# Five block products on GpSimd, and layer 0 and the end of layer 1 in another order

### Which function is being tuned?

```python
xn = layernorm(x)
s = rope_attention(xn, wq, wk, wv, wo)                # one head, 1024 keys
g = silu(fp4_ffn(xn, w_gate, w_up, w_down))            # width 352, inner width
x = x + s * g
xn = layernorm(x)
s = fast_weight_attention(xn, w_qkvb, w_o, ln_g, ln_b) # 16 heads of 64; the scan runs over the 2 sequences
g = silu(moe(xn, Wr, br, W1, b1, W2, b2))              # 4 experts of 512, top 2
x = x + s * g

def fp4_quant_dequant(x):                              # of xn, w_gate, w_up, w_down and the hidden rows
    xb = x.reshape(shape[:-1] + (shape[-1] // 16, 16))
    scale = maximum(max(abs(xb)) / 6.0, 1e-12)
    xn = xb / scale
    q = GRID[searchsorted(MID, abs(xn))] * sign(xn) * scale
```

### Which lines change?

Five block products of the quantizations (xn by its scale, the gate and up weights by inverse and scale, the down weights by inverse and scale) move from VectorE to GpSimd. The lists of VectorE, ScalarE and TensorE in layer 0 are put in another order: the second pair of key rotations stands behind the rounding of the gate and up weights, the scores are issued as cosine and sine parts, the row maxima and exponentials of sequence 1 stand earlier, and the rounding and scaling of both sequences' hidden rows stand back to back, ahead of the gates of sequence 0. ScalarE takes the size of the down weights ahead of its copies of the gate and up weights, before as after. In layer 1 the sum over the features of group 0 stands behind the last features, the ranking of the experts ahead of it, GpSimd's products run in the order 0, 2, 1, 3, and the transposes, copies and output matmuls of the heads run in halves, some of them between the last expert matmuls. The smaller moves in the first 16 us, in the last coefficients and in the last gates are left out below.

```diff
+            def by_block(q, part, a, n):
+                return gp.tensor_tensor(a.rearrange("p (n k) -> p n k", k=BLK), a.rearrange("p (n k) -> p n k", k=BLK),
+                                        q[part][:, 0:n].unsqueeze(2).broadcast_to([P, n, BLK]), ALU.mult)
+
+            pool.wait_ge(x_rounded, 1)
+            by_block(q_x, 1, xq[:, :], SEQS * D // BLK).then_inc(xq_ready, 1)
             pool.wait_ge(q_prod, 1)
             gp.tensor_tensor(QR[:, 0, :, :], QP[:, 0, 0, :, :], QP[:, 0, 1, :, :], ALU.add).then_inc(qr_ready, 1)
+            pool.wait_ge(w_inverse, 1)
+            by_block(q_w, 3, WGU_ALL[:, :], 2 * 3 * D // BLK).then_inc(w_scaled, 1)
             pool.wait_ge(q_prod, 3)
             gp.tensor_tensor(QR[:, 1, :, :], QP[:, 1, 0, :, :], QP[:, 1, 1, :, :], ALU.subtract).then_inc(qr_ready, 1)
+            pool.wait_ge(w_rounded, 1)
+            by_block(q_w, 1, WGU_ALL[:, :], 2 * 3 * D // BLK).then_inc(wgu_quant, 1)
+            pool.wait_ge(d_inverse, 1)
+            by_block(q_d, 3, WD[:, :], FF0 // BLK).then_inc(d_scaled, 1)
+            pool.wait_ge(d_rounded, 1)
+            by_block(q_d, 1, WD[:, :], FF0 // BLK).then_inc(wd_quant, 1)
...
             product(0, 0, 1)
+            product(2, 2, 3)
             product(1, 1, 2)
             product(3, 1, 3)
-            product(2, 2, 3)
...
-            normalise(1)
+            normalise(1, 0, 1)
             act.wait_ge(x_scaled, 1)
             size(q_x, xq[:, :], 0, SEQS * D).then_inc(x_sized, 1)
-            copy_xnT(1)
-            normalise(2)
-            copy_xnT(2)
-            normalise(3)
-            copy_xnT(3)
+            normalise(1, 1, 4)
             act.wait_ge(wvo_done, 1)
             sc.activation(WVO[:, :], YY[:, 896:1024], ACT.Copy).then_inc(wvo_ready, 1)
-            size_weights()
+            normalise(2, 0, 4)
+            copy_xnT(1)
+            copy_xnT(2)
+            normalise(3, 0, 4)
             act.wait_ge(xqT_done, 1)
             sc.activation(xqT[:, :, :].rearrange("p t k -> p (t k)"), YY[:, 512:768], ACT.Copy).then_inc(xqT_copied, 1)
+            copy_xnT(3)
+            size_weights()
...
+            gate(1)
+            exp_scores(1, 0)
             size_hidden(0)
-            gate(1)
+            exp_scores(1, 1)
             copy_pT(0)
             copy_pT1(0)
             act.wait_ge(wdT_done, 1)
             sc.activation(WDT[:, 0:2, :].rearrange("p c d -> p (c d)"), YY[:, D:3 * D], ACT.Copy).then_inc(wdT_copied, 1)
             sc.activation(WDT[0:96, 2, :], YY[0:96, 3 * D:4 * D], ACT.Copy).then_inc(wdT_copied, 1)
-            exp_scores(1, 0)
-            exp_scores(1, 1)
+            copy_pT(1)
+            size_hidden(1)
             copy_hidden(0)
             copy_at(0)
-            size_hidden(1)
+            copy_pT1(1)
             tanh_down(0)
-            copy_pT(1)
-            copy_pT1(1)
+            copy_hidden(1)
             copy_at(1)
+            tanh_down(1)
             copy_x1T(0)
-            copy_hidden(1)
-            tanh_down(1)
 
 
             def relu(n):
@@ -427,9 +444,9 @@
                 sc.activation(EX[:, n, :], EX[:, n, :], ACT.Exp, scale=-1.0).then_inc(qk_exp, 1)
 
             relu(0)
+            copy_x1T(1)
...
-            wgu, bw, ew = WGU_ALL[:, :], slice(0, 2 * 3 * D // BLK), slice(0, 2 * 3 * D)
-            dve.wait_ge(wgu_in, 16)
-            kw = mark(block_max(q_w, wgu, bw))
-            need(k)
-            times(q_x, 1, a, a, b).then_inc(xq_ready, 1)
-            need(kw)
-            kw = mark(block_scale(q_w, bw))
             cosine(0)
-            need(kw)
-            kw = mark(block_inverse(q_w, bw))
+            dve.wait_ge(wd_in, 16)
+            kd = mark(block_max(q_d, wd, bd))
+            cosine(1)
             sine(0)
-            need(kw)
-            times(q_w, 3, wgu, wgu, bw).then_inc(w_scaled, 1)
-            cosine(1)
             sine(1)
-            bd = slice(0, FF0 // BLK)
-            dve.wait_ge(wd_in, 16)
-            kd = mark(block_max(q_d, WD[:, :], bd))
             dve.wait_ge(w_sized, 1)
             kw = mark(rounded(q_w, wgu, ew))
             need(kd)
             kd = mark(block_scale(q_d, bd))
             need(kw)
-            kw = mark(rounded(q_w, wgu, ew))
+            rounded(q_w, wgu, ew).then_inc(w_rounded, 1)
+            cosine(2)
+            cosine(3)
             need(kd)
-            kd = mark(block_inverse(q_d, bd))
-            need(kw)
-            times(q_w, 1, wgu, wgu, bw).then_inc(wgu_quant, 1)
-            need(kd)
-            times(q_d, 3, WD[:, :], WD[:, :], bd).then_inc(d_scaled, 1)
-            cosine(2)
+            block_inverse(q_d, bd).then_inc(d_inverse, 1)
             sine(2)
-            cosine(3)
-            dve.wait_ge(d_sized, 1)
-            kd = mark(rounded(q_d, WD[:, :], slice(0, FF0)))
             sine(3)
-            need(kd)
-            kd = mark(rounded(q_d, WD[:, :], slice(0, FF0)))
 
             def half_max(t, h):
                 dve.wait_ge(scores_done, ((1, 3), (2, 4))[t][h])
@@ -632,8 +643,13 @@
                 v.tensor_scalar(nmax[:, t:t + 1], smax[:, t, 0:1], smax[:, t, 1:2], -SCALE0, ALU.max, ALU.mult).then_inc(nmax_ready, 1)
 
             half_max(0, 0)
+            half_max(1, 0)
+            dve.wait_ge(d_sized, 1)
+            kd = mark(rounded(q_d, wd, ed))
+            km = half_max(0, 1)
             need(kd)
-            times(q_d, 1, WD[:, :], WD[:, :], bd).then_inc(wd_quant, 1)
+            rounded(q_d, wd, ed).then_inc(d_rounded, 1)
+            row_max(0, km)
...
-            ks = silu(0)
-            km = half_max(0, 1)
+            need(silu(0))
+            times_up(0)
+            dve.wait_ge(h_read, 1)
+            need(mark(block_max(q_h, sg[:, 0, :], b[0])))
+            k0 = half_scales(0)
+            km = half_max(1, 1)
+            need(k0)
+            k0 = mark(half_inverse(0))
+            row_max(1, km)
+            need(k0)
+            times(q_h, 3, sg[:, 0, :], sg[:, 0, :], b[0]).then_inc(h_scaled, 1)
+            ks = silu(1)
+            dve.wait_ge(p_ready, 2)
+            kr = mark(v.tensor_tensor(rall[:, 0:1], rsum[:, 0, 0:1], rsum[:, 0, 1:2], ALU.add))
             need(ks)
-            times_up(0)
-            row_max(0, km)
-            dve.wait_ge(h_read, 1)
-            link(block_max(q_h, sg[:, 0, :], b[0]))
-            k0 = half_scales(0)
-            need(k0)
-            link(half_inverse(0))
-            times(q_h, 3, sg[:, 0, :], sg[:, 0, :], b[0]).then_inc(h_scaled, 1)
-            km = half_max(1, 0)
+            times_up(1)
             dve.wait_ge(h_sized, 1)
             k0 = mark(rounded(q_h, sg[:, 0, :], e[0]))
-            km = half_max(1, 1)
+            dve.wait_ge(h_read, 2)
+            k1 = mark(block_max(q_h, sg[:, 1, :], b[1]))
             need(k0)
             k0 = mark(rounded(q_h, sg[:, 0, :], e[0]))
-            row_max(1, km)
+            need(k1)
+            k1 = half_scales(1)
+            need(k1)
+            k1 = mark(half_inverse(1))
             need(k0)
             times(q_h, 1, sg[:, 0, :], sg[:, 0, :], b[0]).then_inc(hq_ready, 1)
-            need(silu(1))
-            times_up(1)
-            dve.wait_ge(h_read, 2)
-            link(block_max(q_h, sg[:, 1, :], b[1]))
-            k1 = half_scales(1)
-            dve.wait_ge(p_ready, 2)
-            kr = mark(v.tensor_tensor(rall[:, 0:1], rsum[:, 0, 0:1], rsum[:, 0, 1:2], ALU.add))
-            need(k1)
-            k1 = mark(half_inverse(1))
-            need(kr)
-            kr = mark(v.reciprocal(rinv[:, 0:1], rall[:, 0:1]))
             need(k1)
             times(q_h, 3, sg[:, 1, :], sg[:, 1, :], b[1]).then_inc(h_scaled, 1)
+            need(kr)
+            k0 = mark(v.reciprocal(rinv[:, 0:1], rall[:, 0:1]))
+            dve.wait_ge(p_ready, 4)
+            kr = mark(v.tensor_tensor(rall[:, 1:2], rsum[:, 1, 0:1], rsum[:, 1, 1:2], ALU.add))
+            need(kr)
+            kr = mark(v.reciprocal(rinv[:, 1:2], rall[:, 1:2]))
             dve.wait_ge(h_sized, 2)
-            k1 = mark(rounded(q_h, sg[:, 1, :], e[1]))
+            need(mark(rounded(q_h, sg[:, 1, :], e[1])))
+            need(mark(rounded(q_h, sg[:, 1, :], e[1])))
+            times(q_h, 1, sg[:, 1, :], sg[:, 1, :], b[1]).then_inc(hq_ready, 1)
...
             features(0)
-            s0 = sum_features(0)
             features(1)
             s1 = sum_features(1)
             dve.wait_ge(small_done, 1)
@@ -764,80 +779,77 @@
             dve.wait_ge(rows_in, 16)
             v.scalar_tensor_tensor(nlg[:, :, :], SM[:, :, HEADS:SMALL], -1.0, ROWS[:, 2 * D:].unsqueeze(1).broadcast_to([P, SEQS, EXPERTS]),
                                    ALU.mult, ALU.subtract).then_inc(logits_read, 1)
+            features(2)
             dve.wait_ge(logits_read, 1)
             v.tensor_reduce(nlmax[:, :], nlg[:, :, :], axis=X_AX, op=ALU.min).then_inc(logits_ready, 1)
-            features(2)
-
-
-            full = [P, SEQS, EXPERTS, EXPERTS]
```

(198 more changed lines are left out.)

75 lines of the change are left out of this document (32 added, 43 removed).

### What does the profiler show before the change?

How to read it: one execution, slowest core, us unless ns; L and a number is a source line. 1 busy time by engine, 2 the same in 40 slices (tenths; PEclk the granted TensorE clock), 3 DMA queues, 4 the chain that set the end, 5 groups by cost and what they waited for, 6 DMA issues and landing times.

```text
span 82.5 us, 1070 instructions; the slowest of 8 cores (79.1 to 82.5 us)
## 1 busy us (share of the span) xinstructions
PE 68.0 (82%) x337; PEld 47.6 (58%) x337; DVE 64.6 (78%) x190; ACT 41.7 (51%) x90; POOL 18.8 (23%) x25
## 2 busy tenths in 40 slices
PE   2991057998999799996879999996999999999800
PEld 2990036652445344784766543443699998999800
DVE  0002999899999999999672569967999999997970
ACT  0610059379712323995813497799955546156000
POOL 4000454670000000000040020468995000000130
PEclk9999955589999999999999999999999999999999
DMA  0799999999999500000000000000000000000011
GB/s 1 100 110 354 402 369 278 304 262 236 362 329 303 185 4 0 8 4 0 0 0 0 0 0 0 0 0 0 0 8 0 0 0 0 0 4 0 0 32 32
DMA packets 3485, 7.60 MB, mean 92 GB/s; under 512 B 404, under 2 KB 920, under 8 KB 3352
## 3 DMA queue, kind: packets, MB, share of 16 engines
q1 hardware_dynamic: 2776, 6.10, 25.9%
q10 hardware_dynamic: 704, 1.44, 5.1%
HBM read 7.41 MB, written 0.13 MB: 91 GB/s over the span
## 4 chain that ended last, share of the span: by engine, by line
PE 49%; DVE 21%; ACT 13%; DMA 8%; issue 3%; POOL 2%; POOLq 1%; DVEq 0%
PE R L1098 9%; DMA X<-in_x 8%; PE HH L1088 6%; PE R L1039 4%; PE R L929 4%; ACT XN_ROPE L427 3%; ACT XNT L447 3%; PE HH L940 2%; ACT XN_ROPE L423 2%; PE R L963 2%; DVE smax L628 2%; PE R L934 2%; PE HH L1039 2%; PE R L964 2%; PE YY L1039 2%
## 5 line engine op out<-in xcount | busy, mean ns | idle before, releaser
L285 POOL TENSOR_TENSOR PRT<-KCS 128x1024 f32<-128x1024 f32 x4 | 9.4, 2354 | 5.0 <-DVE KCS L744 5.0
L1098 PEld LDWEIGHTS R<-W,hT 128*128 128x128 f32 x64 | 8.9, 191 | 1.0 <-ACT hT L454 0.4
L486 DVE BATCH_NORM_STATS2 st<-X 128x6 f32<-128x128 f32 x16 | 3.5, 277 | 7.7 <-DMA X<-in_x 7.7
L1098 PE MATMUL R<-W,hT 128*128 128x128 f32 x64 | 9.4, 278 | 0.0
L315 ACT ACTIVATE XN_ROPE<-X,nmr,rstd 128x128 f32<-128x128 f32 x14 | 5.8, 482 | 6.3 <-DVE nmr L504 6.3
L454 ACT ACTIVATE hT<-HH,B 128x256 f32<-128x256 f32 x14 | 6.2, 477 | 4.4 <-PE HH L1088 2.5
L1088 PE MATMUL HH<-x1T,W 128*128 128x256 f32 x28 | 8.2, 387 | 0.2 <-DVE KCS L744 0.2
L929 PE MATMUL R<-ident,XN_ROPE 128*128 128x128 f32 x16 | 4.3, 370 | 4.8 <-DVE XN_ROPE L507 4.5
L280 POOL TENSOR_TENSOR rstd<-ve,minus_half 128x1 f32<-128x1 f32 x2 | 1.4, 702 | 29.1 <-DVE ve L711 29.1
L1039 PE MATMUL R<-WB,x1T 128*128 128x512 f32 x16 | 7.6, 598 | 0.0
L929 PEld LDWEIGHTS R<-ident,XN_ROPE 128*128 128x128 f32 x16 | 2.6, 176 | 7.3 <-DVE XN_ROPE L507 4.9
(11 more groups left out here) (224 smaller groups left out, 153.6 us busy)
## 6 DMA issues: line engine op xcount, KB each, us to landing
WB<-in_w_qkvb SPq DMA_DIRECT2D x1, 1546.0 KB, 17.0
W<-in_w SPq DMA_DIRECT2D x1, 1024.0 KB, 20.0
X<-in_x SPq DMA_DIRECT2D x2, 256.0 KB, 7.4
X<-in_x ACTq DMA_DIRECT2D x2, 256.0 KB, 7.6
XN_ROPE<-in_rope SPq DMA_DIRECT2D x1, 512.0 KB, 11.9
XN_ROPE<-in_rope ACTq DMA_DIRECT2D x1, 512.0 KB, 12.1
WO<-in_w_o SPq DMA_DIRECT2D x1, 512.0 KB, 18.5
WGU<-in_w_gate_up SPq DMA_DIRECT2D x1, 384.0 KB, 9.4
```

Source lines behind the costliest of these rows:

```text
L285: gp.tensor_tensor(PD[:, n, :], F[:, f0, :], F[:, f1, :], ALU.mult).then_inc(prod_ready, 1)
L1098: last = mm(y, hT[:, f % 8, t * P:(t + 1) * P], W2[:, f, :], start=f == ex * FT, stop=f == (ex + 1) * FT - 1)
```

### What were the times without the change?

| | |
|---|---|
| median of 2 runs | 84.15 us (83.91 to 84.39) |
| the profiled execution's own time | 84.26 us |
| span of its slowest core | 82.5 us (cores 79.1 to 82.5) |
| busy PE / DVE / ACT / POOL over the span | 68.0 / 64.6 / 41.7 / 18.8 us |

### What did the forecast say?

The prediction took VectorE to bound layer 0. From 84.15 us it took 1.4 for earlier last features, added 0.6 given back on VectorE and took 0.4 for split outputs: about 82.9 us, range 81.3 to 84.5.

### What happened to the run time?

The edit saved 2.5% of the run time.

The changed kernel takes 82.25 us (median of 11 runs) against 84.47 us (10 runs) for the kernel before beside it. The ratio is 0.9752, interval 0.9704 to 0.9799: 2.1 us less. On another chip, beside the last of the experiments, it was 0.9622 (0.9562 to 0.9682), so one kernel's ratio differs by over a per cent between chips. Medians are over all executions, while ratios leave out those in which one die ran slower. Forecast were 82.9 us and 1.25 us less than before.

The account below looks back on a forecast made before the run.

Parts of the forecast that it names:

- VectorE bounds layer 0: Layer 0: VectorE busy 15.81 of the 16 us up to 31 us; the five products take it about 3.2 us.
- The products on GpSimd bring the weights no earlier: Layer 0 weight chain: product ends near 26.4 us against 25.7 before; gate matmuls start about 1 us later.
- The row maximum of sequence 0 near 30 instead of 32.3 us: Layer 0, VectorE: the row maximum of sequence 0 was expected near 30 us instead of 32.3.
- the length of the hidden rows' list: Layer 0: second sequence's hidden rows ready near 41 us, not 43.7; x1 rows 0.6 later (sequence 0), 2 earlier (sequence 1).
- the mis-sized term of the sum: Layer 1: the last features end near 56.2 us instead of 57.6, a gain of 1.4 us.
- ScalarE's eight passes in one line: ScalarE, layer 1: eight passes of about 1.05 us run without a gap from about 46.3 to 54.9 us.
- 0.6 us given back on VectorE: Layer 1, before the last tanh: feature group 0's sum adds 1.2 us, less 0.6 of ranking moved ahead.
- 0.4 gained by the outputs in halves: End of layer 1: the split outputs give perhaps 0.4 us.
- The strongest way to the other side: GpSimd's broadcast products take twice the estimate, gate matmuls slip 3 us more, VectorE waits for the gates' tanh: about 85.9 us.

Follow-up runs that it names:

- the last of the experiments: On the third chip, the changed kernel with the two score matmuls put back (84.24 us, 0.9942) and with layer 1's order of before again (82.09 us, 0.9674).

### Why was the prediction right in direction and too small?

**The main cause.** VectorE's list sets the time of layer 0, and it needs three things at once: the five products off it, the two score matmuls of sequence 0's second half ahead of the gate matmuls in TensorE's list, and the hidden rows of both sequences back to back, with the second down projection ahead of layer 1's matmuls. Each of the three, put back alone in the changed kernel, takes most of the gain away. In one execution some cores are 1.4 us and more behind others before the down weights are sized, so cores of like pace are compared here, counted from their own first x rows: cores 0, 2 and 5 of the kernel before and 0, 1, 3 and 7 of the changed one. Such a core ends at 73.3 us in the kernel before and at 71.4 in the changed one. It ends at 73.2 to 73.4 us with the products back on VectorE, at 73.6 to 73.7 with the two score matmuls back behind the gate matmuls (VectorE then waits 2.65 us in one place), and at 73.1 to 73.3 with the hidden rows as before (VectorE then waits 2.5 us for the second down tanh). The ratios agree, each difference with 0.6 to 1.1 us of uncertainty. The two score matmuls put back took the ratio from 0.9622 to 0.9942 on one chip: 2.7 of 3.2 us. On another chip a kernel that differs from the changed one only in layer 1's order had 0.9635, the one with the products back 0.9887 and the one with the hidden rows as before 0.9812: 2.1 and 1.5 us. And the five products alone, moved in the kernel before, made it slower (ratio 1.0055, 1.0019 to 1.0091). VectorE then waited 2.8 us, most of it for the size of the down weights, the tanh of the gates and scores that TensorE had behind the gate matmuls. Since each part is needed for most of the gain, the parts do not add up.

**VectorE bounds layer 0: right, but not by its busy time alone.** It was busy 15.81 of 16 us. Yet 3.3 us less of work gained nothing until the matmuls that its list waits for had moved too.

**The products on GpSimd bring the weights no earlier: right, sizes a little high.** I took 1.8 and 0.9 us from the 2.35 us of a 1024-column product; they took 1.50 and 0.79. The size of the down weights was to begin about 1.1 us later and the gate matmuls to start about 1 us later. Between cores of like pace both are 1.2 us later (17.06 to 18.22 and 18.43 to 19.64 us). The two slowest cores, laid side by side as they stand, show only 0.4 us for both, because that of the kernel before is of the slower pace. ScalarE's old place for that size, ahead of the gate copies, costs little here: the size ends at 27.05 and TensorE's transposes of the weights only at 27.25.

**The row maximum of sequence 0 near 30 instead of 32.3 us: right.** It ended at 29.51 us. Between cores of like pace it moved by 2.05 us, where 2.3 were forecast. The forecast took it from VectorE's room alone; it also needs the early scores, since with the products alone moved the maximum started at 32.75 us, and at 32.12 in the kernel before.

**The step that failed: the length of the hidden rows' list.** From the row maximum near 30 us to the second sequence's hidden rows near 41 the forecast left 11 us, close to the 11.4 us of the kernel before. It took 9.3 us (29.51 to 38.84): from the first gate step to the end of the last hidden product it is 9.0 us, and VectorE is idle for some 0.2 us of it. So the x1 rows of sequence 0, which stand behind these rows, came not 0.6 us later but 0.7 us earlier between cores of like pace, and those of sequence 1 3.5 us earlier and not 2. This is the mis-sized term of the sum: the last features were to start 1.4 us earlier and start 2.3 us earlier between cores of like pace (3.1 between the slowest ones). These 0.9 us are about the gap between the 1.25 us forecast and the 2.0 to 2.1 us measured.

**ScalarE's eight passes in one line: right.** Its third relu started at 52.06 after a wait of 1.13 us, and now starts at 48.68 with none. The eight passes take 8.7 us, from 44.58 to 53.26, with one other wait of 0.28 us.

**0.6 us given back on VectorE, 0.4 gained by the outputs in halves: the sum came out, in part by luck.** Between cores of like pace the lead shrinks from 2.3 us at the last features to 1.7 at the last tanh, and grows again to 2.0 at the end. But 0.5 of the 0.6 us are lost at the first gelu, where ScalarE now comes to its table load ahead of the first expert matmul and waits 0.57 us; that was not in the forecast. With layer 1's order of before in the changed kernel, the last tanh starts only 0.2 us earlier and the span ends 0.2 us later. So the new order costs 0.2 us ahead of the tanh, where 0.6 were forecast, and gains 0.4 behind it. The ratios are too coarse for this: 0.9976 (0.9933 to 1.0018) with layer 1 alone changed, and 0.9674 beside 0.9622 with layer 1 as before.

**The strongest way to the other side** (GpSimd's broadcast products at twice the estimate) did not happen: they took less than the estimate, and the rotations that read PSUM beside them kept their 0.6 to 0.7 us. The Trainium skill, page "SBUF — State Buffer", section "Who interferes with whom", has VectorE's two-input operations contend with GpSimd only when both inputs lie in SBUF; by that rule the PSUM reads run free, and the trace agrees with 1.28 us for two rotations beside the 1.50 us product.

**Left open.** On a chip that granted the lower clock the changed kernel itself was not run. The version with the two score matmuls put back lost 2.9% there against the kernel before, at 0.82 against 0.88 of granted clock, where on a chip at 0.95 it was 0.6% faster. Whether the full change keeps its gain on such a chip is not shown. Nor is what puts some cores of one execution 1.4 us and more behind others, or whether that happens less often in the changed kernel. The smaller moves in the first 16 us were in every kernel with the changed layer 0, so their own part in the gain is not known.

### What carries over to other kernels?

Work taken from the busiest engine is worth nothing while its list waits for what another list keeps behind something slow. Here 3.3 us of products moved alone cost 0.5%; the same move was part of a gain of 2.5 to 3.8% once two matmuls were issued earlier and the list behind them was put back to back. Before moving work off an engine, walk the other engines' lists for what that engine will wait for next, and move both. When an interleaved list is put back to back, sum its own instructions afresh from the first to the last; mine was 1.7 us too long, and the rows behind it moved on the wrong side. And count from the arrival of the data, between cores of like pace: the slowest cores of the two kernels differed by 1.4 us that were there before the down weights were sized.

### What did the runs show of the hardware that was not expected?

A GpSimd product whose second operand is one scale for each block of 16 is cheaper than one of two full operands: 0.61 against 0.73 us for 256 columns, and 1.50 us for 768, where 2.36 us for 1024 full columns, scaled, would give an estimated 1.77. The Trainium skill, page "GPSIMD Engine Reference", section "3.1 Elementwise — side-by-side cycle accounting", has a two-input operation about twice as long as on VectorE (1.96 times at 2048 columns); here it is 1.50 against the 0.94 and 0.89 us of VectorE, 1.6 to 1.7 times.

One chip of the three granted TensorE on average 0.82 to 0.88 of full speed on nearly all cores, with the kernel before at 88.5 instead of 84.6 us. For the changed kernel with its two score matmuls put back the clock fell for good, from 1.00 to 0.81, between 23 and 26 us of the span. With layer 1 alone changed, on the same chip, it fell between 49 and 53 us:

```profile
PEclk9999555569999999999999998888888888888888
```
